# Cross and local attention layers: two batches as one run of 32 steps

## The edit

The batches of x0, x1 and w2 become one run of 32 steps each. The first passes of batch 1 start at step 13 of batch 0, the values and normalization of the last head pairs of batch 0 are done in the first steps of batch 1, the transposes of the layer norm of batch 1 go to step 5 of batch 0, its projections to steps 7 to 14, the output product of batch 0 to steps 6 and 7 of batch 1, and the statistics of the next layer's norm to step 9. All of these use the three rotating slots. 18 unused products that filled TensorE ahead of each second projection go in these layers, as a projection with a slot given has none. Projections of batch 1 are staged in `xn`, not in the `area` that holds the exponents. In w2 the values of batch 1 lie beside those of batch 0 in `vs`, one column further (a row of 33 instead of 32), so that the column of ones between them serves both. GpSimd zeroes the rows of the maxima for the second batch, half by half.

```diff
-    if ("attn", "s1", 1) in out:
-        i, j = out.index(("turn", ATT["s1"]["ln"], 1)), out.index(("attn", "s1", 1))
-        out[i:j + 1] = [("attn", "s1", 1)] + out[i:j]
+    for a in RUNS:
+        if ("attn", a, 1) in out:
+            i, j = out.index(("turn", ATT[a]["ln"], 1)), out.index(("attn", a, 1))
+            out[i:j + 1] = [("attn", a, 1)] + out[i:j]
     return out
 
 
-WITHIN = [("turn", ATT["t2"]["ln"], 1), ("proj", "t2", 1), ("post", "t2", 0),
-          ("turn", ATT["s1"]["ln"], 1), ("proj", "s1", 1), ("post", "s1", 0)]
+RUNS = ("x0", "s1", "x1", "w2")
+WITHIN = [s for a in (*RUNS, "t2") for s in (("turn", ATT[a]["ln"], 1), ("proj", a, 1), ("post", a, 0))]
+RUN_STATS = {("norm", ATT[a]["ln"] + 1, 0): a for a in RUNS}
...
+SHORT_AT = {"cross": {("ln", 0): 5, ("ln", 1): 5, ("q", 0): 7, ("q", 1): 9},
+            "win": {("ln", 0): 5, ("ln", 1): 5, ("q", 0): 7, ("k", 0): 8, ("q", 1): 10, ("k", 1): 11, ("v", 0): 12, ("v", 1): 14}}
+SHORT_LOADS = {"cross": {(0, 10): ("q", 0), (1, 0): ("q", 1)},
+               "win": {(0, 9): ("q", 0), (0, 10): ("k", 0), (1, 0): ("q", 1), (1, 2): ("k", 1)}}
+SHORT_POST, SHORT_STATS = {6: 0, 7: 1}, 9
...
-    bs = range(B) if kind == "self" else (b,)
-    tasks = [("p1", b_, p, u) for b_ in bs for p in range(HP) for u in range(units)]
+    tasks = [("p1", b_, p, u) for b_ in range(B) for p in range(HP) for u in range(units)]
     lead = {"self": units + 5, "cross": 6, "win": 6}[kind]
-    start, ahead = tasks[:lead], [[] for _ in range(n_steps * len(bs))]
-    for i, t in enumerate(tasks[lead:]):
-        ahead[i].append(t)
-    order = [(start, j) for j in range(lead)] + [(row, 0) for row in ahead]
-    for n, (b_, p) in enumerate((b_, p) for b_ in bs for p in range(HP)):
+    first, half = HP * units, HP * units // 2
+
+    def row_of(n):
+
+        k = n - first
+        if kind == "self" or k < 0:
+            return n - lead
+        return max(n - lead, n_steps - 3 + k // 2, n_steps + 4 + (k - half) // 2 if k >= half else 0)
+
+    start, ahead = tasks[:lead], [[] for _ in range(n_steps * B)]
+    for n, t in enumerate(tasks):
+        if n >= lead:
+            ahead[row_of(n)].append(t)
+    for n, (b_, p) in enumerate((b_, p) for b_ in range(B) for p in range(HP)):
         after = (n + 1) * units - 1 + (2 if kind == "self" else 1)
-        row, _ = order[min(after, len(order) - 1)]
-        j = row.index(tasks[after]) + 1 if after < len(tasks) else len(row)
-        row.insert(j, ("t", b_, p))
-    if kind == "self":
-        return start if b == 0 else [], ahead[b * n_steps:(b + 1) * n_steps]
-    return start, ahead
+        row = start if after < lead else ahead[row_of(after)]
+        row.insert(row.index(tasks[after]) + 1 if after < len(tasks) else len(row), ("t", b_, p))
+    return start if b == 0 else [], ahead[b * n_steps:(b + 1) * n_steps]
...
-        vs = sb("vs", [P, TB, H, 32], F32)
+        vs = sb("vs", [P, TB, H, 33], F32)
...
-        relaxed += [s for s in sched if s == ("norm", ATT["x1"]["ln"], 0)]
+        relaxed += [s for s in sched if s in RUN_STATS]
+
+        def second_v(a, b):
+
+            return (a, b) == ("w2", 1)
+
+        def staged_out(eng, a):
+
+            for t, m in split_order(a):
+                j = split_no[(a, t, 1, m)]
+                eng.wait_ge(sem(f"stout{j % 2}"), at(f"stout{j % 2}", j))
+
+        def staging(a, b):
+
+            return st_run if b == 1 and a in RUNS else st
...
+            if b and i in [ATT[a]["ln"] for a in RUNS]:
+                return xnf[:, c * L:(c + 1) * L]
...
-                    elif kind == "self" and b and i == 1:
+                    elif a in RUNS and b and i == 1:
                         values(len(steps) - 2, 0)
+                    if kind in SHORT_AT and b == 0:
+                        for piece in [piece for piece, step in SHORT_AT[kind].items() if step == i]:
+                            if piece[0] == "ln":
+                                ln(ATT[a]["ln"], 1, (piece[1],), "third")
+                            else:
+                                proj(a, 1, [piece], "third")
+                    if kind in SHORT_AT and b and i in SHORT_POST:
+                        post(a, 0, (SHORT_POST[i],), "third")
...
-                if kind != "self" or b:
+                if kind == "top" or b:
...
+                    if c == 0 and ("turn", i, b) in WITHIN and i != ATT["t2"]["ln"]:
+                        filled(act, ("ln", i, b, CC - 1))
...
+                        if kind in SHORT_AT and b == 0:
+                            for (t, m), step in SHORT_AT[kind].items():
+                                if step == i and t == "ln" and m:
+                                    ln(ATT[a]["ln"], 1)
+                                elif step == i and t in "qk":
+                                    split_evac(t, a, 1, m, L, ATT[a]["qb" if t == "q" else "kb"])
...
+                    elif per == 2 and b:
+                        normalize(HP - 2 + i // 2, i % 2, 0)
...
-                    if kind == "self" and b and i == GUEST_STATS:
-                        ln(ATT["x1"]["ln"], 0, stats_only=True)
-                last = (HP - 2, HP - 1) if per == 2 else (HP - 1,) if b else ()
+                    if kind in SHORT_AT and b == 0:
+                        for (t, m), step in SHORT_AT[kind].items():
+                            if step == i and t == "ln" and m:
+                                turn(ATT[a]["ln"], 1)
+                            elif step == i and t == "v":
+                                tokens_v(a, 1, m)
+                            elif step == i and t in "qk":
+                                split(t, a, 1, m, L)
+                    if kind in SHORT_AT and b and i in SHORT_POST:
+                        update(a, 0, SHORT_POST[i], ATT[a]["gate"])
+                    if b and i == (GUEST_STATS if kind == "self" else SHORT_STATS):
+                        ln(ATT[a]["ln"] + 1, 0, stats_only=True)
+                last = () if b == 0 else (HP - 2, HP - 1) if per == 2 else (HP - 1,)
...
+                    elif per == 2 and b and qh and kind != "top":
+                        pack(HP - 2 + p, 0)
                     elif per > 2 and p and i % per == 3:
                         pack(p - 1)
                     elif per > 2 and b and i == 3:
                         pack(HP - 1, 0)
                     if kind == "self" and b == 0 and i - 4 in GUEST_AT:
                         guest(*GUEST_AT[i - 4])
+                    if kind in SHORT_AT and b == 0:
+                        for (t, m), step in SHORT_AT[kind].items():
+                            if step + 1 == i and t in "qk":
+                                stack(t, a, 1, m, L)
+                    if kind in SHORT_AT and (b, i) in SHORT_LOADS[kind]:
+                        t, m = SHORT_LOADS[kind][b, i]
+                        stack_in(sp, t, a, 1, m, L)
```

More of the change, by code:

```diff
@@ L298, in build @@
         mhalves = sb("mhalves", [P, 2, 2, 2, TB], F16)
-        mt = sb("mt", [2 * TB, MP, P], F16)
+        mtr = sb("mt", [P, MP, P], F16)
+        mt = mtr[0:2 * TB]
         rec = sb("rec", [P, 32], F32)
@@ L303, in build @@
         wrs = sb("wrs", [P, 2, CC, NE], F16)
-        router_s = sb("router_s", [P, B, 72], F32)
+        router_s = mtr[:].rearrange("p a b -> p (a b)").bitcast(F32)[:, 0:B * 72].rearrange("p (b n) -> p b n", b=B)
         hts = ht[:].rearrange("p b c n -> p (b c n)").bitcast(F16).rearrange("p (b s c n) -> p b s c n", b=B, s=2, c=CC)
@@ L323, in build @@
         vsf = vs[:].rearrange("p a b c -> p (a b c)")
-        top_p = [vsf[:, 1024 + i * UT:1024 + (i + 1) * UT].rearrange("p (r s) -> p r s", s=TS) for i in range(4)]
+        top_p = [vsf[:, 1056 + i * UT:1056 + (i + 1) * UT].rearrange("p (r s) -> p r s", s=TS) for i in range(4)]
         ks_rest = ks[:].rearrange("p a b -> p (a b)").bitcast(F32).rearrange("p (a n) -> p a n", a=H)[:, :, 128:128 + UT // 2]
@@ L431, in landed @@
         def landed(t, m, par, *call):
-            if call == ("s1", 1):
+            if call and call[0] in RUNS and call[1] == 1:
                 return f"{t}in{m}_run"
@@ L694, in ln, with proj @@
                     mm.then_inc(sem(f"full{k}"), 1)
-            def proj(a, b, ms=range(CC), slot=None):
+            def proj(a, b, pieces=None, slot=None):
                 w, _, _ = att_views(a)
                 pe.wait_ge(sem("sp_" + a), at("sp_" + a, "all"))
-                for t, m in [tm for tm in split_order(a) if tm[1] in ms]:
+                both = ATT[a]["kind"] in ("self", "win")
+                pieces = pieces or split_order(a) + [("v", g) for g in range(2) if both]
+                for t, m in [tm for tm in pieces if tm[0] != "v"]:
                     lo = (0 if t == "q" else C) + m * P
@@ L711, in proj @@
                     mm.then_inc(sem(f"full{k}"), 1)
[L712 to L719, removed]
+                for g in [tm[1] for tm in pieces if tm[0] == "v"]:
+                    k = open_slot(pe, ("v", a, b, g), slot)
```

(64 more changed lines are left out.)

## The program it belongs to

```python
# cross (x0, and x1 without the modulation)
xq = _ada_ln(x_q, t_vec, Wss_q, bss_q)
q = (xq @ Wq + bq).reshape(B, Lq, nh, dh)
scores = jnp.einsum('bqhd,bkhd->bhqk', q, k) / jnp.sqrt(jnp.float32(dh))
attn = jax.nn.softmax(scores, axis=-1)
out = jnp.einsum('bhqk,bkhd->bqhd', attn, v).reshape(B, Lq, H)
return x_q + (out @ Wp + bp)
...
# local (w2)
qkv = h @ w_qkv + b_qkv
qkv = jnp.roll(qkv, -SHIFT, axis=1)
qkv = qkv.reshape(B, nw, WIN, 3, H, D)
scores = jnp.einsum('bnqhd,bnkhd->bnhqk', q, k) / jnp.sqrt(jnp.float32(D)).astype(h.dtype)
attn = jax.nn.softmax(scores, axis=-1)
o = jnp.einsum('bnhqk,bnkhd->bnqhd', attn, v).reshape(B, L, C)
o = jnp.roll(o, SHIFT, axis=1)
return o @ w_so + b_so
```

## Baseline

| what | value |
|---|---|
| median of three runs | 1768.05 us (1764.79 to 1774.11) |
| profiled execution | 1767.48 us, span 1765.7 us |
| TensorE busy | 1318.5 us (75%) |
| VectorE busy | 1233.6 us (70%) |
| ScalarE busy | 745.5 us (42%) |
| GpSimd busy | 519.4 us (29%) |
| mean granted TensorE clock | 0.828 |
| layer x0, exponents of batch 0 and of batch 1 | 84.3 to 116.2 us, 152.3 to 183.4 us |
| layer x1, the same | 689.2 to 720.1 us, 753.1 to 784.9 us |
| layer w2, the same | 942.0 to 976.1 us, 1028.9 to 1063.4 us |

### One profiled run, no edit

How to read it: one execution, slowest core, us unless ns; L and a number is a source line. 1 busy time by engine, 2 the same in 40 slices (tenths; PEclk the granted TensorE clock), 3 DMA queues, 4 the chain that set the end, 5 groups by cost and what they waited for, 6 DMA issues and landing times. The chain is left out here.

```text
span 1765.7 us, 25608 instructions
## 1 busy us (share of the span) xinstructions
PE 1318.5 (75%) x9073; PEld 692.0 (39%) x9073; DVE 1233.6 (70%) x3108; ACT 745.5 (42%) x1102; POOL 519.4 (29%) x387
## 2 busy tenths in 40 slices
PE   2586958888787787778886755355658997999996
PEld 2423521112121123325564544232434647655565
DVE  8567477888889857675537485999988684334443
ACT  0242305666666673245423232566652222244431
POOL 6353107000103013332306632666664501000000
PEclk9866857999999997759995867565668998899998
DMA  5413421011010003410033533021004100100000
GB/s 183 123 43 67 123 42 57 18 47 37 19 27 7 7 7 88 98 26 31 1 82 78 127 64 85 1 52 31 10 15 135 55 1 13 31 1 13 13 13 12
DMA packets 58413, 83.06 MB, mean 47 GB/s; under 512 B 18653, under 2 KB 29154, under 8 KB 58032
## 3 DMA queue, kind: packets, MB, share of 16 engines
q1 hardware_dynamic: 42544, 54.29, 12.0%
q10 hardware_dynamic: 12192, 15.61, 4.8%
q0 software_dynamic: 3552, 11.54, 2.2%
HBM read 52.05 MB, written 17.25 MB: 39 GB/s over the span
## 5 line engine op out<-in xcount | busy, mean ns | idle before, releaser
L1268 ACT ACTIVATE area<-psum 128x1024 f32<-128x1024 f32 (+1 forms) x352 | 348.4, 1025 | 359.0 <-PE psum L803 300.4
L1562 DVE TENSOR_REDUCE mhalves<-psum 128x2 f16<-128x1024 f32 x256 | 307.9, 1224 | 42.8 <-PE psum L743 35.5
L833 PE MATMUL psum<-area,vs 128*32 128x512 f32 (+1 forms) x1408 | 229.2, 730 | 4.0 <-ACT area L1268 2.7
L803 PE MATMUL psum<-qs,ks 49*128 49x512 f16 (+1 forms) x640 | 140.0, 444 | 61.0 <-DVE mhalves L1562 20.1
L1976 POOL TENSOR_SCALAR vare<-mv 128x8 f32<-128x8 f32 x16 | 4.5, 282 | 550.3 <-DVE mv L1510 550.2
L743 PE MATMUL psum<-ks,qs 49*128 49x512 f16 x512 | 104.6, 407 | 60.1 <-ACT area L1268 48.9
L595 PE MATMUL psum<-ht,wm 128*128 128x512 f16 x576 | 131.2, 390 | 14.1 <-ACT area L1297 8.2
L791 PE MATMUL psum<-identf,vs 128*77 128x128 f32 x256 | 57.3, 396 | 95.9 <-POOL vs L2057 82.0
L803 PEld LDWEIGHTS psum<-qs,ks 49*128 49x128 f16 (+1 forms) x640 | 32.7, 104 | 242.3 <-issue 114.7
L1564 DVE TENSOR_REDUCE m<-psum 128x8 f16<-128x616 f32 (+1 forms) x96 | 88.4, 936 | 47.9 <-PE psum L751 46.9
L595 PE MATMUL psum<-wm,area 128*128 128x256 f16 (+1 forms) x904 | 113.2, 287 | 7.5 <-DVE area L1875 2.4
(11 more groups left out here) (233 smaller groups left out, 2392.1 us busy)
## 6 DMA issues: line engine op xcount, KB each, us to landing
scratch<-area SPq DMA_DIRECT2D x24, 512.0 KB, 4.5
qs<-scratch ACTq DMA_DIRECT2D x72, 128.0 KB, 4.7
ht<-onorm SPq DMA_DIRECT2D x288, 32.0 KB, 2.0
qs<-scratch SPq DMA_DIRECT2D x48, 128.0 KB, 4.1
ks<-scratch ACTq DMA_DIRECT2D x27, 128.0 KB, 7.2
stage<-in_L_xcond_w_m_dram POOLq DMA_DIRECT2D x12, 256.0 KB, 3.3
stage<-in_L_xcond_e_w_dram POOLq DMA_DIRECT2D x12, 256.0 KB, 3.0
ks<-scratch SPq DMA_DIRECT2D x21, 128.0 KB, 5.2
```

The source lines that it names most:

```text
L803: mm = pe.matmul(sl[k][0:nk, j * 512:(j + 1) * 512], ks[lo:lo + HALF, 2 * p + j, at_:at_ + nk], qs[lo:lo + HALF, p, qh * 512:(qh + 1) * 51 ...
L833: mm = pe.matmul(o[32 * c:32 * c + 32, :], vs[0:nk, vt, 2 * p + j, :], e[qh][0:nk, j, :], start=(kt == 0), stop=(kind != "self" or kt == T ...
L1268: act.activation(pr[0:nk, n % RP, :], src[0:nk, :], ACT.Exp, scale=SCALE).then_inc(free(("s", a, b, i)), 1)
L1562: dve.tensor_reduce(mhalves[:, p % 2, n, :, t:t + 1], src, AX.X, ALU.max, negate=True).then_inc(free(("p1", a, b, p, u)), 1)
```

## Timing with the edit

Run time went up by 2.2%.

The changed kernel took 1806.49 us (1804.92 to 1808.35), the kernel before 1766.45 us: a ratio of 1.0218, 95% interval 1.0186 to 1.0251, so 40 us slower. Both are medians of four runs. Its profiled execution took 1807.28 us, with a span of 1805.5 us.

A forecast was written before the change was run, and what follows sets the result against it. TensorE at its lower clock was taken to set the pace. Removing 121.9 us of gaps, less 84 us of returning work and 12 us for slots, saves 26 us: 1740 us, range 1708 to 1762.

The forecast's parts named there:

- The DMAs should take their moved work in their idle time.: In the loops, DMAs, at most 9% busy, should absorb their moved work in idle time; no cost was set.
- the three stretches without exponents, 121.9 us: Between the attention loops: 36.1 us first cross layer, 33.0 us second, 52.8 us local layer, all removed.
- The moved work comes back at a clock between the levels, 84 us.: On TensorE inside the loops: 56 us at gap speed, about half as much again at the expected clock, 84 us.
- 12 us for held slots.: In the loops, pieces hold one of three PSUM slots while ScalarE and VectorE empty them: 4 us a layer.
- The split of the forecast, 8, 6 and 12 us by layer: Savings of about 8 us in the first cross layer, 6 us in the second, 12 us in the local layer.
- The slower side: Run clock stays 0.50, moved work doubles to 112 us, slots stall each run 8 us more: about 1782 us; slower 0.06.

## Looking back

### Why the prediction was wrong

It forecast 1740 us and a gain of 26 us; the kernel became 40 us slower.

**The main cause.** The projections of batch 1 go to DRAM and come back in the layout of heads. In the run of 32 steps TensorE comes to the first passes that read them before they have landed, and as it works in program order, everything behind waits too. Its waits for this reload rose from 3.2 to 14.6 us in x0, from 2.9 to 14.0 in x1 and from 2.8 to 21.9 in w2, together from 8.9 to 50.5 us. With the reload alone left out the kernel took 1763.94 us, level with the one before (1767.01), and in its trace the three layers were 48.1 us shorter than in the changed kernel. With the reload kept but issued earlier on its queue it took 1776.52 us.

**"The DMAs should take their moved work in their idle time."** This step failed: the forecast put the wait for the queries and keys to go out and come back at nothing, and it measured 50.5 us. The step looked at how busy the DMA engines were (at most 9% in a loop) and not at how long one dependent chain takes: evacuation, store, reload, landing. In the profile after, the store of 512 KB takes 3.1 us at the median, the six loads of one half 2.7 to 3.2 us to issue in x0, and a load 4.7 us to land: an estimate of about 11 us from these. In x0 TensorE had only 3.4 us of steps and short waits between the end of the second projection and the first pass that reads the reloaded rows (124.5 to 127.9 us). The Trainium skill, page "DMA: Bandwidth & Descriptors", section "Anatomy of one DMA — SWDGE (gpsimd) path", gives a fit of 2.0 us plus bytes at 436 GB/s for a DMA of another queue kind; for 512 KB that makes an estimate of 3.2 us, and the trace agrees with 3.1.

**What was overlooked in the gap.** The prediction took the three stretches without exponents, 121.9 us, as time to be removed, and put 84 us of work back. TensorE was busy in 81.8 us of them, so only 40 us were idle, and the waits of the moved work had to stay well under that. What the sum left out is that the gap was also an overlap: the output product of batch 0 (7.07 us in x0) ran while the queries went out and back. The change moved that product to steps 6 and 7 of batch 1, behind the reload it used to cover. No run put it back beside the reload, so what that alone would give isn't known.

**A queue in order.** Not in the prediction at all: the reload shares the Sync queue with packs, row transfers and stores, each waiting for its producer. In x0 the first half's reload left 8.6 us after its own store, behind the store of the second half, and 2.8 us after it once it stood ahead; the second half's left at 151.9 us, although the last product that reads those rows had started at 142.7. Putting both ahead gave 30 us back, in three layers. In the kernel before, nine of the twelve loads of this reload in x0 went out on ScalarE's queue and three on the Sync queue; the change put all twelve on the Sync queue. No run put them back. The same page and section of the Trainium skill say that DMA engines don't wait on semaphores and any such wait is taken on the issuing sequencer; the traces agree: the first half's reload went out at 127.7 us behind the store that waited, and at 119.2 us once it stood ahead of it.

**"The moved work comes back at a clock between the levels, 84 us."** The moved transposes, projections and output products took 22.5 us in x0, 21.9 in x1 and 28.9 in w2, 73 us: as forecast in the cross layers (22.5 each), 10 less in w2. Two wrong sizes met in that. A projection piece took 3.5 us in the gap (two in 7.04 us), not the 2.6 that lie between two evacuations; and the clock was not half way everywhere. In x0 the first piece took 4.9 us at a granted clock of 0.55, near the lower level; in w2 most took 2.8 us. Left with one third of their products, the projections gave only 13 us back in all (1793.75 us).

**"12 us for held slots."** TensorE's waits behind the evacuations of moved norm and projection pieces are 8.8 us in x0 (3.5, 1.8, 2.3 and 1.2), 7.7 in x1 and 12.7 in w2: 29 us where 12 were set. This term was mis-sized, and it is part of why even the run without a reload ended at 1764 and not at 1740 us. Another part is a wait for the next layer's norm, 3.4 us at the end of x0. That norm moved from the start of batch 1 to its ninth step. With it two steps earlier, on top of the early reload, the kernel took 1775.57 us, less than 1 us off, so its share isn't shown.

**The sum again.** With what the trace shows, 121.9 - 73 - 29 - 50.5 is a loss of some 31 us, and the three layers grew by 32.7. The split of the forecast, 8, 6 and 12 us by layer, does not follow from its own terms either: they give about 10, 6 and 10.

**The slower side.** The case named for it, a clock of 0.50 and longer stalls at the norm, was put at 1782 us. Its own terms give that only if the stalls are 8 us a layer in all; with 8 us more than the 4 already set they give 1794. Either way it missed the mechanism, and the time was beyond it.

**Left open.** Some 7 us of the 40 lie outside the three layers: s1 took 4.7 us more (472.9 to 477.5) and what follows w2 2.5. With the early reload the three layers are within 1.3 us of the kernel before, and the loss that stays is these two. In s1 the number of products is the same, TensorE's busy time 7.2 us more and its mean clock 0.92 instead of 0.94. In the other traces s1 took 473.3 us at 0.94 (no reload), 477.5 at 0.92 (early reload, and thinner projections) and 469.8 at 0.96 (early reload and earlier norm). The traces show the clock as the difference, not what moved it.

### What to carry to other kernels

Before a gap between two loops is closed, subtract the work inside it from its length, and list what overlaps inside it: a product that covers a DMA round trip should stay beside that round trip when it moves (the traces suggest it; no run tried it). Price a store and reload as one chain of latencies against the steps that stand between producer and first reader, not by the DMA engines' busy share. And where a prefetch shares an in-order queue with transfers that wait for late producers, its place in that queue decides when it starts.

### What the runs showed of the hardware

The mean granted clock of a stage hid what the merging did to it. Over the whole of x0 it was 0.60 before and after, over x1 0.65. Inside x0 of the changed kernel it was 0.50 at 144 to 154 us, where TensorE was busy for 8.9 of 10 us with attention steps alone. It was 0.62 at 164 to 174 us, where the first half of the output product ran from 167.9 us on, and 0.90 in the next 10 us, which hold the second half (174.9 to 178.6). Before, it had been 0.78 in the gap and 0.50 in the loop behind it.

The mean clock of s1, 2444 products in every trace, was between 0.92 and 0.96. TensorE's busy time there went from 377 to 363 us and the layer's length from 477.5 to 469.8, also between two kernels that differ only in other layers. That is more than several of the terms that the prediction argued about.
